# Six groups of the output: x2 written early, the product added in DRAM by accumulating transfers

**Profile.** The page is one execution under the profiler, slowest core; times in us unless marked ns, Lnnn a source line. Parts: engine busy times, 40 slices in busy tenths (PEclk is TensorE's granted clock), DMA queues, the critical chain, the costliest instruction groups (busy, mean ns, idle before and its releaser), DMA issues.

```text
span 391.6 us, 5194 instructions
## 1 busy us (share of the span) xinstructions
PE 380.5 (97%) x1957; PEld 291.7 (74%) x1957; DVE 249.7 (64%) x382; ACT 168.3 (43%) x296; POOL 80.2 (20%) x67
## 2 busy tenths in 40 slices
PE   7999999999999999999999999999999999999893
PEld 3776877678888877788888767888887778995341
DVE  2658888845376664353666643547889622887993
ACT  6435688312265563122555631126576410244131
POOL 2001422412113233121132231211322303000000
PEclk9699999999999999999999999999999999999998
DMA  6897564198600000073000000670000499891235
GB/s 198 284 287 248 178 211 162 33 331 170 84 1 0 2 0 0 2 110 50 3 0 2 2 0 2 102 164 2 0 0 3 143 292 252 119 236 32 102 121 210
DMA packets 81961, 40.48 MB, mean 103 GB/s; under 512 B 52344, under 2 KB 72840, under 8 KB 81808
## 3 DMA queue, kind: packets, MB, share of 16 engines
q1 hardware_dynamic: 69280, 37.80, 36.6%
q10 hardware_dynamic: 12480, 1.56, 2.9%
q0 software_dynamic: 176, 0.79, 0.7%
HBM read 26.38 MB, written 13.75 MB: 102 GB/s over the span
## 4 chain that ended last, share of the span: by engine, by line
PE 90%; DVE 4%; ACT 3%; issue 1%; DVEq 0%; POOL 0%; ACTq 0%
PE ps L598 39%; PE ps L583 21%; PE ps L581 5%; PE ps L608 5%; PE ps L534 4%; PE ps L629 4%; PE ps L754 3%; PE ps L734 2%; PE ps L663 2%; PE ps L631 2%; PE ps L495 1%; PE ps L548 1%; PE ps L517 1%; DVE q_fp L1283 1%; PE ps L687 1%
## 5 line engine op out<-in xcount | busy, mean ns | idle before, releaser
L951 POOL TENSOR_TENSOR h_lo<-a_buf,h_hi 128x512 fp32r<-128x512 f32 (+1 forms) x44 | 57.6, 1308 | 142.8 <-ACT h_hi L854 142.8
L598 PE MATMUL ps<-x_hi,gate_w 128*128 128x512 f32 (+1 forms) x176 | 69.8, 397 | 0.1
L598 PE MATMUL ps<-x_hi,up_w 128*128 128x512 f32 (+1 forms) x176 | 69.7, 396 | 0.1
L598 PE MATMUL ps<-x_lo,gate_w 128*128 128x512 f32 (+1 forms) x176 | 69.5, 395 | 0.0
L583 PE MATMUL ps<-down_w,h_hi 128*128 128x512 f32 (+1 forms) x176 | 69.4, 394 | 0.0
L583 PE MATMUL ps<-down_w,h_lo 128*128 128x512 f32 (+1 forms) x176 | 69.4, 394 | 0.0
L598 PE MATMUL ps<-x_lo,up_w 128*128 128x512 f32 (+1 forms) x176 | 69.3, 394 | 0.0
L1211 DVE TENSOR_TENSOR a_buf<-a_buf,b_buf 128x512 f32<-128x512 f32 (+1 forms) x44 | 54.3, 1233 | 11.6 <-ACT a_buf L895 9.8
L881 ACT ACTIVATE a_buf<-ps,gate_sc 128x512 f32<-128x512 f32 (+1 forms) x44 | 30.2, 686 | 27.8 <-POOL h_lo L951 25.5
L1206 DVE TENSOR_TENSOR b_buf<-ps,b_buf 128x512 f32<-128x512 f32 (+1 forms) x44 | 30.1, 685 | 18.7 <-ACT b_buf L884 14.5
L583 PEld LDWEIGHTS ps<-down_w,h_lo 128*128 128x128 f32 (+1 forms) x176 | 33.1, 188 | 9.8
(11 more groups left out here) (177 smaller groups left out, 486.8 us busy)
## 6 DMA issues: line engine op xcount, KB each, us to landing
x_nat<-in_x SPq DMA_DIRECT2D x4, 1024.0 KB, 7.3
out<-x_nat SPq DMA_DIRECT2D x16, 256.0 KB, 2.3
turned<-x_nat SPq DMA_DIRECT2D x12, 256.0 KB, 3.3
x_nat<-in_down_q SPq DMA_DIRECT2D x11, 256.0 KB, 3.0
x_nat<-in_gate_q SPq DMA_DIRECT2D x10, 256.0 KB, 6.4
x_nat<-in_up_q SPq DMA_DIRECT2D x10, 256.0 KB, 7.9
edges<-zeros SPq DMA_DIRECT2D x4, 512.0 KB, 9.6
xt<-turned SPq DMA_DIRECT2D x6, 256.0 KB, 3.6
```

Source lines behind the costliest of these rows:

```text
L598: last = mm(ps[0:k, bank(ic, 2 * m), :], w[:, H * ic + c * k:H * ic + (c + 1) * k], part[:, c, :], start=c == 0 and part is x1_hi, stop=c ...
L951: nc.gpsimd.tensor_tensor(h_lo[0:k, ic, :], a_buf[0:k, ic % 2, :], plain(h_hi[0:k, ic, :]), ALU.subtract).then_inc(h_lo_ready, 1)
```

**Old kernel.**

| what | us |
|---|---|
| time, median of 3 runs (lowest to highest) | 393.2 (392.94 to 393.34) |
| the profiled execution: its time | 393.41 |
| the profiled execution: its span | 391.6 |
| TensorE busy in the span | 380.5 (97%) |
| VectorE, ScalarE, GpSimd busy | 249.7, 168.3, 80.2 |
| mean of one f32 add of x2 on TensorE (L734), each in two instructions | 612 ns an instruction |
| last matmuls of the program: start, length | 383.67, 1.90 |
| last eviction of ScalarE: two instructions, start, length | 385.60, 1.26 |
| last eviction of VectorE: two instructions, start, length | 385.73, 1.41 |

**Computes.**

```python
def _L1_ffn_ref(x, weight):
    x2 = x.reshape(-1, K)                                  # K = N = 512
    x_scale, w_scale = _compute_scale(x2), _compute_scale(weight)
    out = jnp.matmul(_quantize_fp8(x2, x_scale).astype(jnp.float32),
                     _quantize_fp8(weight.T, w_scale).T.astype(jnp.float32))
    out = out * (1.0 / x_scale * (1.0 / w_scale))
    return out.reshape(B, S, N)

x = x + _L0_ffn_ref(_L0_cond_ref(x, cond_128, ...), ...)   # this sum is called x2 below
x = x + _L1_ffn_ref(_L1_cond_ref(x, cond_128, ...), ...)   # a convolution of 9 taps, then the product
return x
```

**Modification.** Six groups (the first two of each of tiles 0 to 2) become "accumulated": SyncE writes their x2 to the output once the convolution's last loads are issued; in the last stage ScalarE writes the scaled product alone over `x_nat`, and GpSimd adds it to the output in DRAM with a transfer that accumulates. The fused groups of tiles 0 to 2 are now the last two of each tile, where they were the first three; in tile 3 they stay the first two, and VectorE keeps the other two of that tile.

```diff
+ACCUMULATED = 2 * (TILES - 1)
...
         def fused(g):
-            return g % TG < (3 if g < LATE else 2)
+            return g % TG >= 2 if g < LATE else g % TG < 2
+
+        def accumulated(g):
+            return g < LATE and g % TG < 2
+
+        def moved_by_act(g):
+            return fused(g) or accumulated(g)
...
         def wait_evicted(engine, g):
-            if fused(g):
+            if moved_by_act(g):
...
         # SyncE, after load_ffn(1)
             for g in range(GROUPS):
+                if accumulated(g):
+                    sp.dma_start(out[g * P:(g + 1) * P, :], x_nat[:, g, :]).then_inc(x2_out, 16)
+            for g in range(GROUPS):
+                if accumulated(g):
+                    continue
                 wait_evicted(sp, g)
                 sp.dma_start(out[g * P:(g + 1) * P, :], x_nat[:, g, :]).then_inc(out_done, 16)
-            sp.wait_ge(out_done, 16 * GROUPS)
+            sp.wait_ge(out_done, 16 * (GROUPS - ACCUMULATED))
+            sp.wait_ge(out_added, 16 * ACCUMULATED)
...
         # ScalarE, last stage
             for g in range(GROUPS):
-                if fused(g):
+                if moved_by_act(g):
+                    if accumulated(g):
+                        act.wait_ge(x2_out, ACCUMULATED * 16)
                     act.wait_ge(ffn_mm, TG * last_step[g // TG] + g % TG + 1)
                     activation(x_nat[:, g, :], ps[:, g % 8, :], copy, scale=out_scale).then_inc(o_act, 1)
...
         # GpSimd, behind all its other work
+            pool.wait_ge(x2_out, ACCUMULATED * 16)
+            for g in range(GROUPS):
+                if accumulated(g):
+                    wait_evicted(pool, g)
+                    nc.gpsimd.dma_start(out[g * P:(g + 1) * P, :], x_nat[:, g, :],
+                                        accum_op=ALU.add).then_inc(out_added, 16)
...
         # VectorE, output(t)
-                    if not fused(g):
+                    if not moved_by_act(g):
```

More of the change, by code:

```diff
@@ L207, in build @@
         ffn_in = sem("ffn_in")
-        out_done = sem("out_done")
+        out_done, out_added, x2_out = sem("out_done"), sem("out_added"), sem("x2_out")
         zero_set, edge_zero = sem("zero_set"), sem("edge_zero")
@@ L317, in fused @@
         def fused(g):
-            return g % TG < (3 if g < LATE else 2)
+            return g % TG >= 2 if g < LATE else g % TG < 2
[3 more added lines that the diff above has]
+            return fused(g) or accumulated(g)
         def evicted_before(g, by_act):
-            return sum(fused(e) == by_act for e in range(g))
+            return sum(moved_by_act(e) == by_act for e in range(g))
         def wait_evicted(engine, g):
-            if fused(g):
+            if moved_by_act(g):
                 engine.wait_ge(o_act, evicted_before(g + 1, True))
```

**After the run.** The edit hardly moved the run time (-0.25%).

| | before | after the change |
|---|---|---|
| time, median us (lowest to highest), 7 runs each | 392.93 (392.25 to 393.34) | 391.86 (391.44 to 392.35) |
| ratio, 95% interval | | 0.9975 (0.9964 to 0.9987) |
| span of the profiled execution | 391.6 | 390.5 |
| last stage: from the first rounding operation to ScalarE's last pair of evictions | 359.21 to 385.60: 26.39 | 359.04 to 383.90: 24.86 |
| the rest: from there to the end of the span | 6.00 | 6.60 |

The kernel became 1.07 us faster. The last stage gave 26.39 - 24.86 = 1.53 us, the rest took 0.60 us back, and the stage began 0.17 us earlier in the profiled execution: 1.53 - 0.60 + 0.17 = 1.10, the difference of the spans.

A forecast was written before the change was run, and what follows sets the result against it. TensorE was taken to bound the last stage from tile 1 on; tile 0's add gives nothing, tile 1 some 0.7 us, tile 2 the rest of its own, about 1.6 us together: 391.7 us, range 390.8 to 393.4.

The forecast's parts named there:

- the part after the last product stays as it was: After the last product: two evictions on each engine and the stores were to stay, so TensorE's earlier end carries through.
- the gain of over 0.2% that was called likeliest: Whole kernel: faster by over 0.2% was given 0.74, within 0.2% 0.14, slower by over 0.2% 0.12.
- TensorE setting the pace from tile 1 on: Last stage: each tile is TensorE's adds of x2, 2.77 us for three groups or 1.91 for two, and 64 products.
- VectorE close enough behind to matter: Last stage: VectorE could stop the gain, but loses three outputs of 0.75 us, so q_fp in tile 1 ends near 371.1.
- a wait of 0.52 us at TensorE's weight load in tile 1: Tile 1, second half: TensorE already waits for q_fp, 0.52 us at the weight load, so VectorE could limit the gain.
- 1.6 us forecast: Last stage: the sum over the tiles, TensorE ending about 1.6 us earlier.
- The add taken out of tile 0: Tile 0, last stage: the removed add, 0.92 us, lies under VectorE's rounding and gives nothing.
- Tile 1 was to give 0.7 us of its 0.92: Tile 1, last stage: its second half starts when q_fp ends, near 371.1 and not 371.85, giving some 0.7 us.
- Tile 2 was to give its own 0.9: Tile 2, last stage: gives the rest of its own 0.92 us where VectorE, further ahead by a second output, keeps up.
- The six early stores of x2: Before the last stage: the x2 stores, 1.5 MB, fall where the transfers are nearly idle.
- the accumulating transfers landed ahead of the last stores: End of kernel: transfers of groups 8 and 9 start near 380, land near 387, sized by a 4.9 us GpSimd transfer.
- The prediction's own way to the other side: End of kernel: accumulating transfers run one behind the other at twice the time or more, landing near 392; kernel about 394.5 us.

**Why the prediction was right, and where it was not.**

The forecast was 391.7 us, 1.5 us below the 393.2 of before; measured were 391.86 and a gain of 1.07 us (ratio 0.9975, 0.9964 to 0.9987). The direction, the cause of the gain and the range held. One step failed, that the part after the last product stays as it was, and it hid two errors that partly cancelled. That the total came near the forecast is in part luck: 0.8 us of the gain come from an effect that the prediction did not have. Without it the gain would have been about 1.07 - 0.8 = 0.3 us (an estimate), inside the range still, but not the gain of over 0.2% that was called likeliest.

**The cause of the gain: TensorE and VectorE are relieved together.** The prediction had TensorE setting the pace from tile 1 on, and VectorE close enough behind to matter. Both are shown. The last stage, in which VectorE rounds and TensorE multiplies, is taken from the first rounding operation to ScalarE's last evictions, which wait for the last product. With the whole change it shrank from 26.39 to 24.86 us. With only one add taken off TensorE in each of three tiles it shrank to 26.16, with only VectorE's three outputs taken away to 26.17. The two engines needed nearly the same time for a tile: before, TensorE 2.77 us of adds and 3.56 of products; VectorE two roundings of 2.7 us each and an output of 0.66, 6.3 us against 6.1. Relieving one meets the other at once. The prediction took VectorE's part from a wait of 0.52 us at TensorE's weight load in tile 1. That overstates it, as the weight load runs beside the products: in the kernel before the products of that tile took 3.78 us, with VectorE's outputs gone 3.56, so the wait cost 0.22 us.

**The size of it: 1.6 us forecast, 1.53 measured.** The add taken out of tile 0 was said to give nothing, because TensorE waits for rounding there: right, the adds of tile 1 start at 367.13 and 366.96, which are the same 0.17 us apart as the starts of the stage. Tile 1 was to give 0.7 us of its 0.92, held back by the rounded blocks (q_fp): it gave 0.66 (the adds of tile 2 start at 373.68 and 372.85, less the 0.17). Tile 2 was to give its own 0.9: it gave 0.87 (the adds of tile 3 start at 380.02 and 378.32, 1.70 us apart, less the 0.83 between those of tile 2). The six early stores of x2 were said to fall where the transfers are nearly idle. They kept the DMA engines at work until the last stage began, 94% of the stretch from 350 to 359 us for 50% before, and cost nothing: TensorE was busy for 8.57 us of that stretch in both kernels.

**The step that failed: that what follows the last product stays, with the accumulating transfers landed ahead of the last stores.** That part went from 6.00 to 6.60 us. Two causes, of opposite sign, both shown:

- The accumulating transfers cost 1.4 us there. The prediction sized them by a plain transfer of GpSimd that landed after 4.9 us, and let them land near 387, which it took to be soon enough. That row was of a transfer of 768 KB, three times a group of the output; a plain transfer of one group took 3.3 us (median) and an accumulating one 5.3, so that the 4.9 came near by luck. They were over by about 387, as said, but the last four stores are issued from 384.6 to 386.1, and until 387 the two shared the 16 DMA engines. With the same transfers made plain, these took 2.4 to 4.3 us to land and not 4.1 to 7.4, and the part after the last product was 5.18 us and not 6.60; with the transfers left out it was 5.23. A megabyte of accumulating costs the 16 engines 5.9 us, one of plain stores 2.7. The prediction's own way to the other side, that an accumulation takes twice the time of a plain transfer, was the right mechanism; its effect was smaller than feared, since the last of them was over near 387 and not near 392.
- The change took 0.8 us out of the same part in a way that no one would read from its diff. VectorE's program became six instructions shorter (572 for 578), and with that the kernel no longer loads a block of instructions amid its last stores: the profile of the kernel before has a packet of 8 KB on q14, a queue that it lists as one of instructions, at 388.8, after which the stores end in some 0.75 us at a rate of one DMA engine. With six tiny memsets added at the very start of a kernel that had the short end, the part after the last product went from 5.18 to 6.05 us and its time from 0.997 of the kernel before to 1.0006; with six instructions taken out of the kernel before, it went from 6.00 to 5.20 us. The time of that last kernel was 0.9992 of the kernel before, with an interval of 0.9981 to 1.0004, so there the effect rests on the trace of one execution.

So of the measured 1.07 us the stage gave 1.53, the instruction block that no longer comes late 0.8, and adding in DRAM took 1.4, which makes 0.9; in the profiled executions the remaining 0.17 is that the stage began earlier, which no run explains. The Trainium skill ("DMA: Bandwidth & Descriptors", section "Queues, rings and completion order") states that each DMA engine takes turns, packet by packet, between the queues that have work for it. The traces agree: while GpSimd's queue had packets, SyncE's got 0.07, 0.12 and 0.10 MB in the three us from 384 to 387, and 0.40 in the next.

**What to carry to other kernels.**

Where two engines take nearly the same time for a tile, work out both before pricing a relief: one of them alone is worth about what the gap between them is (here 0.2 us of 1.5). An accumulating transfer is to be priced at two to three times the engine time of a plain one (here 5.9 against 2.7 us of all 16 engines for a megabyte among the last stores, 2.7% against 1.0% of the engines' span in the whole program), and the last of them has to be over before the last stores start, not before they end: with three of them, the last over before those stores moved data, the part after the last product was 5.18 us, as with none (5.23). And where a kernel ends in stores, look for a packet of an instruction queue among them: an end that moved by half a microsecond or more after a small edit may be that block of instructions, and an experiment that changes the number of instructions on an engine compares it too.

**What the runs showed of the hardware that was not expected.**

A block of instructions loaded while stores are under way holds back the stores. In the part after the last product of the kernel before, the packet on q14 (a queue of instructions) takes 0.3% of 16 engines over 6.0 us, 0.29 us of one engine, and the stores end in some 0.75 us at 27 GB/s. That is about one engine's part of the 380 GB/s or so that all 16 moved. From 390.1 to 390.75 the stores' queue has 6.5% of the 16 engines' time, which is one sixteenth: fifteen engines are done and one comes late. All three kernels with the late packet end so (6.00, 6.02 and 6.05 us after the last product), the four without it and without accumulating transfers among the last stores do not (5.18 to 5.23). It is not the last stores alone. Inside the stage, in the kernel before, another block (q8) fell into the store of a group between 376 and 380, shown in 40 slices of 0.1 us:

```profile
GB/s 410 410 348 328 492 451 369 369 307 369 410 369 348 226 41 20 184 369 410 410 369 328 369 164 21 20 20 41 20 20 21 20 41 20 20 20 21 0 0 0
...
q8 instruction: 1, 0.02, 1.5%
...
out<-x_nat SPq DMA_DIRECT2D x1, 256.0 KB, 3.3
```

The store ends with 1.3 us at 20 GB/s; nothing waits for it there. The Trainium skill ("Runtime: NRT & Kernel Launch", section "Instruction fetch mechanics") describes the fetch of the next block as a transfer of its own that the sequencer starts at block boundaries, at a cost that is mostly hidden. The traces agree as far as the engines' own work goes: beside the q8 block at 376.4 the 64 products of tile 2 take 3.56 us, and the q14 packet comes at 388.8, when VectorE's last work is over (387.1). They differ where stores end the kernel: there it cost 0.8 us. Why the engine falls 0.75 us behind over a packet of 0.29 us was not found out.

The other surprise is the price of the adding itself: in the whole program the accumulating transfers take 3.4% - 0.7% = 2.7% of the 16 engines' span for 1.58 MB, the plain ones of the same bytes 1.7% - 0.7% = 1.0%, and their packets are 864 (1040 - 176) for 480 (656 - 176).
